# Early low-rank loads in a quantised feed-forward, and expert products ahead of the last base products in two mixtures

## The chip, the cores and the metric

The kernel runs on one core of a Trainium2 chip. The core has five engines with queues of their own: TensorE (PE in the profile, with weight loads apart as PEld), VectorE (DVE), ScalarE (ACT), GpSimd (POOL) and SyncE (SP, which issues the transfers here). The metric is the time of one execution on the device in microseconds (us); lower is better. In the trace a matmul of ordinary 32-bit floats shows as two instructions, one of the type fp32r as one.

## The reference, cut to what matters

Activations are `x` of shape (2, 256, 512), 512 rows in all. Eight sublayers follow each other, each added to `x` after a layer normalisation of it: a state-update layer ("rat": a read, an attention of 16 heads, a write, a small feed-forward, a second write), a quantised feed-forward, a cross attention over 512 context positions, a mixture of experts, and then a second state-update layer, a second mixture, a second cross attention and a last feed-forward. Two of them matter here.

```python
def qlinear(x, q, scale, A, Bm):                 # first feed-forward, three of these
    w = (q - 7.5) * (scale * 0.005)[:, None]
    return einsum('bsh,oh->bso', x, w) + 0.02 * (x @ A @ Bm)
g, u = qlinear(x, gate...), qlinear(x, up...)     # 512 -> 1376, A of rank 32
return qlinear(silu(g) * u, down...)              # 1376 -> 512

base = x @ W_base.T + b_base                      # a mixture: 512 -> 512
probs = softmax(x @ W_router.T)                   # 8 experts, the two largest kept, scaled to sum 1
h = einsum('td,erd->ter', x, A)                   # rank 16 for each expert
return base + einsum('ter,eor,te->to', h, B, w) * scaling
```

## The kernel before, in words

The 512 rows are four tiles of 128 rows; `x`, the normalised `xn` and its transpose lie in SBUF throughout. Each engine runs one program written out by hand, layer after layer, and engines wait on each other by counting semaphores; there is no planner. What is queued on an engine runs in that order, so a wait holds up all behind it.

**The state update that ends the first layer** is `rat_write(0, 1)`. VectorE works through two halves `b` of two tiles each (softplus, decays, inputs, `updated`); `updated` adds the new state to `x` tile by tile (line 1681) and counts `xw_ok`. GpSimd does the skip terms (lines 2040 to 2045, count `ah_ok`), ScalarE the exponentials. At its end VectorE gives `x_ok`.

**The front of the first feed-forward** (`feed0` of each engine). SyncE waits for that `x_ok` (line 452) and issues nine transfers: gAraw, uAraw, two pieces each of gBraw and uBraw, dBraw, dAraw and the scale dsc. They land in buffers that share their place with the buffers of the state update's first half. VectorE normalises the tiles, TensorE turns them (line 498), ScalarE copies the turned tile as `xh` (rounded to fp32r), VectorE makes the rest `xl` (line 1718). Weights and activations are split in such pairs so that fp32r products keep their precision: ScalarE copies gA, uA (after the second `xh`), then dA, gB, uB, dB (lines 1292 to 1295, after all the other transfers), and VectorE or GpSimd subtracts the rounded part from the raw one (gB and uB at line 1727 on VectorE, gA and uA at line 2065, dBlo and dA at lines 2073 and 2074 on GpSimd). TensorE then makes the low-rank product of all 512 columns with gA and uA (line 780); ScalarE copies it out as `ug`, VectorE splits it into `us` (lines 1733 and 1734). The main loop runs over eleven column blocks `f` of 128: sixteen base products (line 793), two products with `us` (line 799), then ScalarE, VectorE (lines 1742 to 1749) and GpSimd (line 2080, the tail `hl`) make the hidden block. Block `f` waits for the VectorE product of block `f - 2`.

**A mixture** (`mixture(k)`, k = 0 and 1). TensorE turns the tiles, makes router logits and the experts' inner products (line 997), then base products of tiles 0, 1 and 2 (line 1003, four chunks each). VectorE meanwhile computes the routing in some twenty small steps (lines 1893 to 1919) and gives `hs`. TensorE turns `hs` (line 1023), makes the base product of tile 3 while ScalarE copies `hsT`, and last the four expert products (line 1006), each of which finishes a tile. Behind the first mixture the second state-update layer takes the tiles one by one in `norm(4)` (line 1484 adds the tile to `x`). TensorE's next entry there is `low_turned`, small weight transposes (lines 509 and 511). Behind the second mixture comes the second cross attention.

**The head of a cross attention.** VectorE adds tiles 0 and 1 (`finished`, line 1772), normalises them and fills the query slots (`high`, `low`), then adds, measures and normalises tile 2, adds tile 3, gives `x_ok`, and only then starts the row maxima (line 1807). TensorE turns the queries (line 872), ScalarE copies them, TensorE makes scores (line 883), which take turns with the maxima; the masks and the second pass of scores follow and wait for all four tiles.

## Time and profile before

| what | value |
|---|---|
| three runs | 853.27, 858.67, 859.34 us (median 858.67) |
| profiled execution | 851.98 us |
| its span, first to last instruction | 850.3 us |
| TensorE busy | 711.2 us (84%) |
| VectorE, ScalarE, GpSimd busy | 518.2, 425.4, 237.1 us |
| mean granted clock of TensorE | 0.872 of 2.4 GHz |

A row of the timeline has the start, the duration, the engine, the line of the kernel, the operation, output <- inputs, the sizes and a count; in brackets stands the engine's idle time ahead of it and what ended that. The chain that ended last is followed back from the last instruction: at each step to what released it. A window row has the length of the stretch, then each engine's busy time and instruction count, the granted clock (1.00 is 2.4 GHz, 0.50 is 1.2 GHz), the share of the DMA engines' time and GB/s.

### The profile page before, as it was taken

Reading aid. Unit: us, or ns where it says so; the run is one execution under the profiler, and the core shown is the slowest. Engines: PE = TensorE matmul, PEld = TensorE weight load, DVE = VectorE, ACT = ScalarE, POOL = GpSimd, SP = SyncE. Lnnn points to the kernel's source line nnn. Section 1 sums busy time; section 2 is a strip of 40 time slices with the busy share of each in tenths; the row PEclk is TensorE's granted clock in tenths of the full one; section 3 lists DMA queues with packets and bytes.
Section 4 is the critical chain, followed back from the end, with each engine's and each line's share of the span. In section 5 each row is a group of like instructions: output and inputs, shape, how many; then the busy total and the mean of one; then the engine's idle time right before and its main releaser. Section 6 shows DMA issues by size and latency. Waiting matters only on the chain.

```text
span 850.3 us, 13518 instructions
## 1 busy us (share of the span) xinstructions
PE 711.2 (84%) x5154; PEld 449.6 (53%) x5154; DVE 518.2 (61%) x1246; ACT 425.4 (50%) x598; POOL 237.1 (28%) x390
## 2 busy tenths in 40 slices
PE   5788674489998999997987856729599999969988
PEld 4664362368673444443666536425244444449976
DVE  5666757665365866663577256583677667653571
ACT  3684635356532776665123763610167866653530
POOL 6124313333520100101530422142101133154920
PEclk9966588599995999999998876959589999989999
DMA  9900000400004000000020000000400011013301
GB/s 225 386 29 2 0 1 0 115 1 1 0 1 128 1 2 2 2 2 1 1 88 1 2 0 1 0 0 1 173 2 2 1 45 45 2 44 117 100 1 50
DMA packets 19304, 33.51 MB, mean 39 GB/s; under 512 B 3124, under 2 KB 12744, under 8 KB 18984
## 3 DMA queue, kind: packets, MB, share of 16 engines
q1 hardware_dynamic: 19240, 32.65, 12.3%
q8 instruction: 41, 0.67, 0.3%
q14 instruction: 23, 0.19, 0.1%
HBM read 31.60 MB, written 1.05 MB: 38 GB/s over the span
## 4 chain that ended last, share of the span: by engine, by line
PE 68%; DVE 18%; ACT 5%; POOL 5%; issue 3%; DMA 1%; SPq 0%; DVEq 0%; POOLq 0%; ACTq 0%
PE ps L895 8%; PE ps L883 8%; PE ps L920 6%; PE ps L1044 5%; PE ps L793 4%; PE ps L872 4%; PE ps L906 4%; PE ps L1003 3%; PE ps L1070 3%; PE ps L834 2%; PE ps L713 2%; PE ps L731 2%; DVE u L1650 1%; PE ps L498 1%; DVE w L1664 1%
## 5 line engine op out<-in xcount | busy, mean ns | idle before, releaser
L1807 DVE CUSTOM_DVE_ANT_0 junk<-ps,mask_q 128x512 bf16<-128x512 f32 x256 | 166.5, 688 | 72.2 <-PE ps L883 71.2
L1366 ACT ACTIVATE px<-ps 128x1024 f32<-128x1024 f32 x128 | 131.0, 1024 | 51.8 <-PE ps L906 48.1
L498 PE MATMUL ps<-identr,xn 128*128 128x128 f32 x128 | 30.5, 389 | 73.6 <-DVE xn L1476 48.8
L883 PE MATMUL ps<-kx,qt 50*128 50x512 f32 x256 | 80.6, 532 | 5.8 <-DVE qst L1807 4.9
L895 PE MATMUL ps<-mask,ident 128*32 128x512 bf16 x1024 | 81.5, 396 | 0.0
L920 PE MATMUL ps<-px,vx 128*32 128x256 f32 x1024 | 78.5, 383 | 0.6 <-ACT px L1366 0.6
L2125 POOL CAST mh<-qst 128x8 fp32r<-128x8 f32 x32 | 7.1, 223 | 218.3 <-DVE qst L1807 218.3
L498 PEld LDWEIGHTS ps<-identr,xn 128*128 128x128 f32 x128 | 21.6, 200 | 82.3 <-DVE xn L1476 53.0
L2183 POOL TENSOR_TENSOR wlo<-wraw,whi 128x448 fp32r<-128x448 f32 (+2 forms) x52 | 56.0, 1124 | 19.8 <-ACT whi L1118 19.8
L906 PE MATMUL ps<-qm,kx 50*128 50x512 f32 x256 | 60.8, 417 | 0.0
L883 PEld LDWEIGHTS ps<-kx,qt 50*128 50x128 f32 x256 | 32.8, 195 | 48.7 <-DVE qst L1807 25.3
L1044 PE MATMUL ps<-whi,xqT 128*128 128x448 f32 x128 | 49.1, 383 | 6.0 <-DVE inter L1944 5.5
L872 PE MATMUL ps<-identr,qst 128*128 128x128 f32 x256 | 44.6, 300 | 7.5 <-DVE qst L1795 4.7
L1044 PE MATMUL ps<-wlo,xqT 128*128 128x448 f32 x128 | 48.4, 378 | 0.0
L2028 POOL TENSOR_SCALAR_AFFINE_SELECT p<-p 128x256 f32<-128x256 f32 x64 | 26.1, 443 | 76.2 <-ACT p L1226 76.2
L872 PEld LDWEIGHTS ps<-identr,qst 128*128 128x128 f32 x256 | 28.6, 148 | 34.8 <-issue 34.7
L920 PEld LDWEIGHTS ps<-px,vx 128*32 128x32 f32 x1024 | 30.7, 111 | 28.0 <-issue 1.5
L895 PEld LDWEIGHTS ps<-mask,ident 128*32 128x32 bf16 x1024 | 15.6, 95 | 47.4 <-issue 46.2
L1118 ACT ACTIVATE xnT<-ps 128x512 f32<-128x512 f32 x24 | 14.3, 597 | 49.2 <-PE ps L498 49.1
L1998 POOL TENSOR_SCALAR ve<-mv 128x1 f32<-128x1 f32 (+2 forms) x48 | 13.4, 279 | 88.1 <-DVE mv L1777 31.3
L1118 ACT ACTIVATE qm<-ps 128x512 fp32r<-128x512 f32 x32 | 19.1, 597 | 30.6 <-PE ps L872 30.6
L1118 ACT ACTIVATE qt<-ps 128x512 fp32r<-128x512 f32 x32 | 19.1, 597 | 29.1 <-PE ps L872 29.1
(303 smaller groups left out, 1555.1 us busy)
## 6 DMA issues: line engine op xcount, KB each, us to landing
wraw<-in_wg SPq DMA_DIRECT2D x4, 896.0 KB, 4.9
wraw<-in_wu SPq DMA_DIRECT2D x4, 896.0 KB, 5.9
mw<-in_mw SPq DMA_DIRECT2D x2, 1552.0 KB, 6.3
wraw<-in_wd SPq DMA_DIRECT2D x4, 768.0 KB, 4.5
gq<-in_gq SPq DMA_DIRECT2D x4, 688.0 KB, 15.0
uq<-in_uq SPq DMA_DIRECT2D x4, 688.0 KB, 18.2
dq<-in_dq SPq DMA_DIRECT2D x3, 768.0 KB, 21.4
mst<-in_maskT SPq DMA_DIRECT2D x4, 512.0 KB, 11.0
```

What stands on the lines that cost most here:

```text
L498: mm = pe.transpose(ps[:, 4 + t, c * P:(c + 1) * P], src[:, t, c * P:(c + 1) * P], ident)
L793: pe.matmul(ps[0:w, 2 * m + f % 2, :], v(n)[:, c, fs], v(part)[:, c, :], start=(c == 0 and p == 0), stop=(c == DC - 1 and p == 1))
L872: mm = pe.transpose(ps[:, 7, p * S + qt * P:p * S + (qt + 1) * P], src, ident)
L883: pe.matmul(ps[:, 4 + h, :], v("qt%d" % (u % 2))[rows(h), p * S + qt * P:p * S + (qt + 1) * P], kx[rows(h), gp, b * S2:(b + 1) * S2], star ...
L895: pe.matmul(ps[rs, 2 * (j % 2) + h, :].rearrange("p (n q) -> p n q", n=2), v("ident3")[:, :], v("mask3")[:, kt * (P // SLOT) + c:kt * (P / ...
L906: mm = pe.matmul(ps[:, 2 * (j % 2) + h, :], kx[rows(h), gp, c:c + P], v("qm%d" % (u % 2))[rows(h), :], start=False, stop=True, skip_group_ ...
L920: mm = pe.matmul(ps[s0:s0 + SLOT, 6, 0:S], vx[:, b * KT + kt, 2 * gp + h, :], v("px%d" % (j % 4))[:, h, p * S:(p + 1) * S], start=(kt == 0 ...
L1044: mm = pe.matmul(ps[:, 2 * m + i % 2, 0:W3], v("xqT")[:, c, t * P:(t + 1) * P], w[:, c * W3:(c + 1) * W3], start=(c == 0 and p == 0), stop ...
L1118: return act.activation(dst, src, ACT.Copy, bias=bias, scale=scale)
L1366: act.activation(v("px%d" % (j % 4))[:, :, :], ps[:, bank:bank + 2, :], ACT.Exp)\
L1807: dve.tensor_tensor_reduce(v("junk")[:, h, :], ps[:, 4 + h, :], v("mask_q")[:, qt, :], 1.0, -3.0e38, ALU.add, ALU.max, qst[:, b * QT + qt, ...
L2183: ins = pool.tensor_tensor(v("wlo%d" % HOME[i])[:, at], v("wraw%d" % (i % WS))[:, at], v("whi%d" % HOME[i])[:, at].bitcast(F32), ALU.subtract)
```

## The change

**First feed-forward.** SyncE issues the nine transfers when the second tile of the state update is written, GpSimd has done the first half's skip terms and TensorE the write's products. ScalarE converts gA, uA, gB and uB ahead of the first transposed tile, and dA and dB behind the fourth. GpSimd makes the rests of gA and uA ahead of the normalisation's roots, and scales only gsc there; dsc, dBlo and dA's rest are made in the main loop ahead of the third block's tail. The low-rank product runs in two halves of 256 columns, the first once three tiles are split, and `ug` and `us` are made by halves. New signals: `gsc_in`, `fd_in`, `fd_ok`, `gs_ok`, `da_ok`; `da_ok` is awaited by ScalarE at the sixth block and by TensorE ahead of the down product.

**Mixtures.** TensorE makes base products 0 and 1, turns `hs`, makes the first chunk of base product 2, then experts 0 and 1, the rest of base product 2, expert 2, base product 3, expert 3.

**Second cross attention.** On VectorE the normalisation of tile 2 moves behind the first maximum, the addition of tile 3 and `x_ok` behind the fourth.

```diff
                   .then_inc(q_in[2].sem, 16)
             sp.wait_ge(*m3_ok(0, 1))
-            sp.dma_start(v("gsc")[:, :, :], a["gsc"]).then_inc(ff_in.sem, 16)
-            sp.wait_ge(*x_ok(0, 1))
+            sp.dma_start(v("gsc")[:, :, :], a["gsc"]).then_inc(gsc_in.sem, 16)
+            sp.wait_ge(*xw_ok(0, 2))
+            sp.wait_ge(*ah_ok(1, 1))
+            sp.wait_ge(*w1_ok(1, 2))
...
                 sp.dma_start(v(n)[3 * R0:4 * R0, :], a[n][0:R0, :]).then_inc(ff_in.sem, 16)
-            sp.dma_start(v("dBraw")[:, :], a["dBraw"]).then_inc(ff_in.sem, 16)
-            sp.dma_start(v("dAraw")[:, :, :], a["dAraw"]).then_inc(ff_in.sem, 16)
-            sp.dma_start(v("dsc")[:, :], a["dsc"].partition_broadcast(P)).then_inc(ff_in.sem, 16)
+            sp.dma_start(v("dAraw")[:, :, :], a["dAraw"]).then_inc(fd_in.sem, 16)
+            sp.dma_start(v("dBraw")[:, :], a["dBraw"]).then_inc(fd_in.sem, 16)
+            sp.dma_start(v("dsc")[:, :], a["dsc"].partition_broadcast(P)).then_inc(fd_in.sem, 16)
...
             def feed0():
                 transposes(2, xn, xn_ok, 1)
 
-                pe.wait_ge(*xhl_ok(0, NT))
                 pe.wait_ge(*al_ok(0, 1))
-                for m, n in enumerate(("gA", "uA")):
-                    for c in range(DC):
-                        for p, part in enumerate(("xh", "xl")):
-                            mm = pe.matmul(ps[:, 5 + 2 * m, :], v(n)[:, c, :], v(part)[:, c, :],
-                                           start=(c == 0 and p == 0), stop=(c == DC - 1 and p == 1))
-                mm.then_inc(la_ok.sem, 1)
+                for b in range(B):
+                    pe.wait_ge(*xhl_ok(0, NT if b else 3))
+                    for m, n in enumerate(("gA", "uA")):
+                        for c in range(DC):
+                            for p, part in enumerate(("xh", "xl")):
+                                mm = pe.matmul(ps[:, 4 + b, m * S:(m + 1) * S], v(n)[:, c, :],
+                                               v(part)[:, c, b * S:(b + 1) * S], start=(c == 0 and p == 0),
+                                               stop=(c == DC - 1 and p == 1))
+                    mm.then_inc(la_ok.sem, 1)
...
                     if f == 0:
-                        pe.wait_ge(*us_ok(0, 1))
-                        pe.wait_ge(*fb_ok(0, 2))
+                        pe.wait_ge(*us_ok(0, B))
+                        pe.wait_ge(*fb_ok(0, 1))
...
                 pe.wait_ge(*lc_ok(0, F0 - 1))
+                pe.wait_ge(*da_ok(0, 1))
                 for f in range(F0):
...
+            def base_product(t, chunks=range(DC)):
+                base = v("mw")[:, 0:DC * D].rearrange("p (c n) -> p c n", c=DC)
+                for c in chunks:
+                    pe.matmul(ps[:, t, :], xnT[:, c, t * P:(t + 1) * P], base[:, c, :], start=(c == 0), stop=False)
+
+            def experts(t):
+                pe.matmul(ps[:, t, :], v("hsT")[:, t * P:(t + 1) * P], v("mB")[:, :], start=False, stop=True)\
+                  .then_inc(base_ok.sem, 1)
...
                 logits(3).then_inc(hl_ps.sem, 1)
                 base_product(0)
                 base_product(1)
-                base_product(2)
                 pe.wait_ge(*hw_ok(k, 1))
                 for t in range(NT):
                     mm = pe.transpose(ps[:, 6, t * P:(t + 1) * P], v("hs")[:, t, :], ident)
                 mm.then_inc(ht_ok.sem, 1)
+                base_product(2, range(0, 1))
+                pe.wait_ge(*hT_ok(k, 1))
+                experts(0)
+                experts(1)
+                base_product(2, range(1, DC))
+                experts(2)
                 base_product(3)
-                pe.wait_ge(*hT_ok(k, 1))
-                for t in range(NT):
-                    experts(t)
+                experts(3)
...
             def feed0():
+                act.wait_ge(*fa_in(0, 16 * 2))
+                for n in ("gA", "uA"):
+                    ins = act_copy(v(n)[:, :, 0:3 * R0], v(n + "raw")[:, :, :])
+                ins.then_inc(ah_hi.sem, 1)
+                act.wait_ge(*ff_in(0, 16 * 4))
+                for n in ("gB", "uB"):
+                    ins = act_copy(v(n)[:, :], v(n + "raw")[:, :])
+                ins.then_inc(fh_ok.sem, 1)
                 for t in range(NT):
                     act.wait_ge(*tr_ok(2, t + 1))
                     act_copy(v("xh")[:, :, t * P:(t + 1) * P],
                              ps[:, 4 + t, :].rearrange("p (c q) -> p c q", c=DC)).then_inc(xnT_ok.sem, 1)
-                    if t == 1:
-                        act.wait_ge(*fa_in(0, 16 * 2))
-                        for n in ("gA", "uA"):
-                            ins = act_copy(v(n)[:, :, 0:3 * R0], v(n + "raw")[:, :, :])
-                        ins.then_inc(ah_hi.sem, 1)
-                act.wait_ge(*ff_in(0, 16 * 8))
-
+                act.wait_ge(*fd_in(0, 16 * 3))
                 for r in (0, 2 * R0):
                     act_copy(v("dA")[:, :, r:r + R0], v("dAraw")[:, :, :])
-                for n in ("gB", "uB", "dB"):
-                    ins = act_copy(v(n)[:, :], v(n + "raw")[:, :])
-                ins.then_inc(fh_ok.sem, 1)
-                act.wait_ge(*la_ok(0, 1))
-                act_copy(v("ug")[:, :, :], ps[:, 5:8:2, :], scale=LRS).then_inc(ug_ok.sem, 1)
+                act_copy(v("dB")[:, :], v("dBraw")[:, :]).then_inc(fd_ok.sem, 1)
+                for b in range(B):
+                    act.wait_ge(*la_ok(0, b + 1))
+                    act_copy(v("ug")[:, :, b * S:(b + 1) * S], ps[:, 4 + b, :].rearrange("p (m q) -> p m q", m=2), scale=LRS)\
+                        .then_inc(ug_ok.sem, 1)
...
-                act.wait_ge(*fb_ok(0, 2))
+                act.wait_ge(*fb_ok(0, 1))
...
+                    if f == 5:
+                        act.wait_ge(*da_ok(0, 1))
                     act_copy(v("di")[:, f, :], v("dq")[:, f, :], bias=-QZERO).then_inc(di_ok.sem, 1)
...
-                dve.wait_ge(*ug_ok(0, 1))
                 us, ug = v("us"), v("ug")
                 mid = slice(R0, 2 * R0)
-                step(dve.tensor_copy(us[:, :, :], ug[:, :, :]))
-                dve.tensor_tensor(us[mid, :, :], ug[mid, :, :], us[mid, :, :].bitcast(F32), ALU.subtract)\
-                   .then_inc(us_ok.sem, 1)
+                for b in range(B):
+                    half = slice(b * S, (b + 1) * S)
+                    dve.wait_ge(*ug_ok(0, b + 1))
+                    step(dve.tensor_copy(us[:, :, half], ug[:, :, half]))
+                    dve.tensor_tensor(us[mid, :, half], ug[mid, :, half], us[mid, :, half].bitcast(F32), ALU.subtract)\
+                       .then_inc(us_ok.sem, 1)
+                dve.wait_ge(*gs_ok(0, 1))
                 for f in range(F0):
                     w = F0W[f]
...
@@ -1837,9 +1856,10 @@
                 low(0, 1)
                 finished(2)
                 measured(2)
-                normalised(2)
-                finished(3)
-                dve.sem_inc(x_ok.sem, 1)
+                if k == 0:
+                    normalised(2)
+                    finished(3)
+                    dve.sem_inc(x_ok.sem, 1)
...
                 for m in range(AHEAD):
                     maxima(m)
+                    if k and m == 0:
+                        normalised(2)
+                    if k and m == AHEAD - 3:
+                        finished(3)
+                        dve.sem_inc(x_ok.sem, 1)
                 for j in range(NJ):
...
             def feed0():
-                norm(1)
                 pool.wait_ge(*ah_hi(0, 1))
                 for n in ("gA", "uA"):
                     ins = pool.tensor_tensor(v(n)[:, :, 3 * R0:4 * R0], v(n + "raw")[:, :, 0:R0],
                                              v(n)[:, :, 0:R0].bitcast(F32), ALU.subtract)
                 ins.then_inc(al_ok.sem, 1)
-                pool.wait_ge(*ff_in(0, 16 * 8))
-                for m in (v("gsc")[:, :, :], v("dsc")[:, :]):
-                    step(pool.tensor_scalar(m, m, QSTEP, None, ALU.mult))
+                norm(1)
+                pool.wait_ge(*gsc_in(0, 16))
+                pool.tensor_scalar(v("gsc")[:, :, :], v("gsc")[:, :, :], QSTEP, None, ALU.mult).then_inc(gs_ok.sem, 1)
                 dA, dB = v("dA"), v("dB")
-                pool.wait_ge(*fh_ok(0, 1))
-                step(pool.tensor_tensor(v("dBlo")[:, :], v("dBraw")[0:R0, :], dB[0:R0, :].bitcast(F32), ALU.subtract))
-                pool.tensor_tensor(dA[:, :, R0:2 * R0], v("dAraw")[:, :, :], dA[:, :, 0:R0].bitcast(F32),
-                                   ALU.subtract).then_inc(fb_ok.sem, 1)
-                pool.wait_ge(*fb_ok(0, 2))
                 for f in range(F0):
                     w = F0W[f]
+                    if f == 2:
+                        pool.wait_ge(*fd_ok(0, 1))
+                        step(pool.tensor_scalar(v("dsc")[:, :], v("dsc")[:, :], QSTEP, None, ALU.mult))
+                        step(pool.tensor_tensor(v("dBlo")[:, :], v("dBraw")[0:R0, :], dB[0:R0, :].bitcast(F32),
+                                                ALU.subtract))
+                        pool.tensor_tensor(dA[:, :, R0:2 * R0], v("dAraw")[:, :, :], dA[:, :, 0:R0].bitcast(F32),
+                                           ALU.subtract).then_inc(da_ok.sem, 1)
                     pool.wait_ge(*hh_ok(0, f + 1))
                     pool.tensor_tensor(v("hl")[0:w, f, :], v("gp")[0:w, f % 2, :], v("hh")[0:w, f, :].bitcast(F32),
                                        ALU.subtract).then_inc(hl_ok.sem, 1)
```

## Rows read from the trace of the kernel before

**Rows 1.** The page: the chain that ended last, by engine.
```profile
PE 68%; DVE 18%; ACT 5%; POOL 5%; issue 3%; DMA 1%; SPq 0%; DVEq 0%; POOLq 0%; ACTq 0%
```

**Rows 2.** The chain from 150 to 185 us: start, duration, what.
```profile
155.13 0.34 SPq L454
...
159.15 7.05 DMA dsc<-in_dsc
...
170.14 1.58 DVE gB L1727
171.73 2.62 DVE uB L1727
```

**Rows 3.** The timeline around the front of the first feed-forward, all engines.
```profile
143.25 0.56 DVE L1681 TENSOR_TENSOR x<-x,w 128x384 f32<-128x384 f32 x1
...
161.42 2.61 DVE L1718 TENSOR_TENSOR xl<-ps,xh 128x512 fp32r<-128x512 f32 x4
...
161.61 0.46 POOL L2065 TENSOR_TENSOR gA<-gAraw,gA 128x128 fp32r<-128x128 f32 x1 [0.68 <-ACT uA L1118]
...
164.09 0.79 PE L780 MATMUL ps<-xh,gA 128*128 128x512 f32 x1 [1.41 <-DVE xl L1718]
...
170.26 2.63 POOL L2073 TENSOR_TENSOR dBlo<-dBraw,dB 32x512 fp32r<-32x512 f32 x1 [2.09 <-ACT dB L1118]
...
176.99 0.50 PE L799 MATMUL ps<-us,gB 128*128 128x512 f32 x1 [3.26 <-DVE us L1734]
```

**Rows 4.** The timeline of the first mixture.
```profile
411.29 10.46 PE L1003 MATMUL ps<-mw,xnT 128*128 128x512 f32 x24
...
413.76 3.87 DVE L1906 TENSOR_SCALAR ve<-ve 128x4 f32<-128x4 f32 x1
...
420.73 0.69 DVE L1919 TENSOR_TENSOR hs<-ps,route 128x512 f32<-128x512 f32 x1
...
422.23 0.60 ACT L1118 ACTIVATE hsT<-ps 128x512 f32<-128x512 f32 x1 [10.06 <-PE ps L1023]
...
425.47 3.60 PE L1006 MATMUL ps<-mB,hsT 128*128 128x512 f32 x8
...
426.60 0.69 DVE L1484 TENSOR_TENSOR x<-x,ps 128x512 f32<-128x512 f32 x1 [4.51 <-PE ps L1006]
...
432.07 0.68 DVE L1484 TENSOR_TENSOR x<-x,ps 128x512 f32<-128x512 f32 x1
```

**Rows 5.** The timeline of the second mixture and the attention's head.
```profile
577.09 10.46 PE L1003 MATMUL ps<-mw,xnT 128*128 128x512 f32 x24
...
582.84 0.69 DVE L1919 TENSOR_TENSOR hs<-ps,route 128x512 f32<-128x512 f32 x1
...
592.39 0.69 DVE L1772 TENSOR_TENSOR x<-x,ps 128x512 f32<-128x512 f32 x1 [8.87 <-PE ps L1006]
...
599.51 1.09 PE L872 MATMUL ps<-identr,qst 128*128 128x128 f32 x4 [4.65 <-DVE qst L1795]
...
601.29 0.80 PE L883 MATMUL ps<-kx,qt 50*128 50x512 f32 x2 [0.69 <-ACT qt L1118]
...
603.28 0.69 DVE L1807 CUSTOM_DVE_ANT_0 junk<-ps,mask_q 128x512 bf16<-128x512 f32 x1 [0.19 <-DVE x L1772]
```

**Rows 6.** Three windows: span, length, engines' busy time, granted clock, DMA.
```profile
172.00:177.00 5.00, 1.74 (x9) 1.08 (x7) 4.86 (x3) 0.99 (x2) 3.05 (x2) 1.00 0.00 0
...
598.00:604.00 6.00, 2.93 (x10) 1.72 (x10) 4.72 (x11) 2.34 (x4) 0.79 (x2) 0.53 0.00 0
...
616.00:622.00 6.00, 6.00 (x37) 2.23 (x36) 2.62 (x8) 2.64 (x3) 0.40 (x2) 0.50 0.00 0
```

**Rows 7.** The timeline: matmuls of 256 columns in the second state update's attention.
```profile
454.88 0.72 PE L602 MATMUL ps<-causal,identr 128*128 128x256 f32 x4
```

**Rows 8.** The timeline of the feed-forward's main loop: product of block 3, start of block 5.
```profile
192.90 0.89 DVE L1749 TENSOR_TENSOR gp<-gp,up 128x512 f32<-128x512 f32 x1
...
194.22 0.39 PE L793 MATMUL ps<-xh,gi 128*128 128x512 f32 x1
```

25 lines of the change are left out of this document (11 added, 14 removed).

## The prediction, made before the change was run

> **What bounds the kernel now.** Read first the page's chain that ended last: TensorE holds 68% of it, VectorE 18% and ScalarE 5% [rows 1]. So a change is worth what it takes out of TensorE's waits, or what TensorE waits for. Then the chain of the one stretch that the first half of the change touches, between the state update and the first feed-forward [rows 2]. It leaves the compute engines: SyncE issues nine loads from 155.13, the last (dsc) lands at 159.15 + 7.05 = 166.20, ScalarE converts five tensors until 170.1, VectorE splits gB and uB until 174.3 and then us. TensorE pays for it: it has its low-rank product from 164.09, finishes the base products of the first column block and then stands 3.26 us before the first product with us at 176.99 [rows 3]. So the late loads cost 3.26 us there, no more: the rest of that chain lies beside TensorE's own work.
>
> Then the two mixtures. In the first, hs is there at 420.73 + 0.69 = 421.42, later than it need be because one VectorE step on four numbers takes 3.87 us; the expert products start at 425.47, and VectorE's first addition, which opens the next layer, follows at 426.60 [rows 4]. In the second hs is there at 583.53, but TensorE is still in its base products; the first addition is at 592.39, TensorE is idle 4.65 us before the first query transpose at 599.51, and the first row maximum of the second cross attention is at 603.28 [rows 5]. The windows show the clock at its upper level (1.00, 2.4 GHz) through the 3.26 us wait, and at its lower (0.50, 1.2 GHz) some 15 us into that attention [rows 6].
>
> **Part 1, the front of the first feed-forward.** The loads' gate moves from the end of the state update to the second written tile, 143.25 + 0.56 = 143.81 [rows 3], 11.3 us earlier; all nine should have landed by 166.2 - 11.3 = 154.9. SyncE's queue holds nothing else until the cross attention. The five conversions take 166.2 to 170.1, 3.9 us, and fit on ScalarE before the first transposed tile. VectorE's split of gB and uB (4.2 us now, 3.2 at the 1.58 of gB, the one not held up) comes straight after xl, at 164.0, and is over by 167.2. us, made whole between 171.73 + 2.62 = 174.35 and 176.95 [rows 2, 3], is made in halves of 1.3 us. TensorE may start after three of the four xl operations, 161.42 + 3 x 0.65 = 163.4 instead of 164.09. From 164.09 to the wait it works 9.64 us (176.99 - 3.26 - 164.09); the same from 163.4 ends at 173.05.
>
> The low-rank product is now 32 matmuls of 256 columns, not 16 of 512. Below it costs nothing more (same columns); above, at the 0.72 / 4 = 0.18 us of four 256-column matmuls at high clock [rows 7], about 0.065 us more than half of a 512-column one (0.23) for the thirteen or so that run at high clock: 0.9 us. I take 0.2, since every other row of long matmuls goes by columns. So 173.25. The last half of us: low-rank end near 169.4, a copy of 0.6, the split of 1.3 and some 0.3 between engines, 171.6. That leaves 1.6 us of cover; if it is gone, up to 3.26 us come back. Gain 176.99 - 173.25 = 3.75 us.
>
> Against it: two GpSimd subtractions of 0.46 us (gA, uA) [rows 3] move from beside xl into the state update, where VectorE's chain sets the end. GpSimd's dBlo ran from 170.26 to 172.89, and uB on VectorE, 2.62 against gB's 1.58, shows what it costs when two such operations meet [rows 2, 3]. Bounds 0 and 0.92; I take 0.7, nearer to what that row shows. The Trainium skill ("SBUF — State Buffer", Who interferes with whom) says that a VectorE instruction with two SBUF inputs and a GpSimd one that reads SBUF shut each other out for a whole instruction; by that rule it would be the full 0.92, and the trace agrees with its direction.
>
> GpSimd's dsc, dBlo and dA steps move into the block loop. Two of them would lie between its tails of the second and third block; VectorE's product there ends at 192.90 + 0.89 = 193.79, and TensorE needs it at 194.22 [rows 8]. That is 0.43 us of slack per block, against a GpSimd operation of at most 2.63 us beside it: cost between 0 and 2.2 us once. The product of that row already runs beside one of GpSimd's tails, so I take 0. New waits (gs_ok on VectorE, da_ok on TensorE and on ScalarE at the sixth block) guard work done long before; behind the last stand the remaining conversions of di. Net of part 1: -3.75 + 0.7 = **-3.05 us**.
>
> **Part 2, the first mixture.** One base instruction takes 10.46 / 24 = 0.43 us [rows 4]. Two tiles (sixteen) end at 411.29 + 6.9 = 418.2; then TensorE waits for hs until 421.42, 3.2 us that a third tile fills now. hsT is copied by 422.23 + 0.60 = 422.83, 1.4 us after hs; the transposes and two base instructions fill this. Experts 0 and 1 run from 422.9 to 424.6, and the first addition comes 1.13 us after the first expert starts, at 424.0, 2.6 earlier. But then: six base instructions to 427.2, expert 2 to 428.1, eight to 431.5, expert 3. The fourth addition follows at 431.5 + 1.13 = 432.6, against 432.07 now. The next layer needs all four tiles, and its five small weight transposes, now in TensorE's gaps, queue behind expert 3. Bounds: -2.6 (only the first tile counts) and +3.3 (TensorE's own end, 425.47 + 3.60 = 429.1, becomes 432.4); I take **+0.7 us**, near the fourth addition's 0.5.
>
> **Part 3, the second mixture and the attention behind it.** hs is there at 583.53, two base tiles end at 577.09 + 6.9 = 584.0, so TensorE never waits. Experts start 1.4 later, 585.4, the first addition is at 586.5 instead of 592.39: -5.9. All of VectorE's and GpSimd's steps to the query slots move with it: ready at 599.5 - 5.9 = 593.6 [rows 5]. TensorE has the same 40 instructions and four transposes, dense until 577.09 + 17.2 + 0.45 = 594.75, and turns the queries at once. Now turn to scores takes 1.78 us, and scores 0.80, at low clock. Behind a dense stretch I expect about a third less, and the first maximum at 596.6 (597.4 if the clock is low): -6.7. VectorE's normalisation of tile 2 moves behind that maximum and delays the second by some 0.3; tile 3's addition falls where VectorE waits for a transpose. Bounds -4.8 (the turn alone) and -7; I take **-6.4 us**. Behind it the attention is TensorE's and carries the shift to the end.
>
> **The sum.** -3.05 + 0.7 - 6.4 = -8.75, say -8.7 us. The profiled execution took 851.98 (span 850.3 and 1.7 around it), so it would take 843.3. The three runs have 853.27, 858.67 and 859.34, median 6.7 above the profiled one; on that median the forecast is 858.67 - 8.7 = **850.0**, a gain of 1.0%.
>
> **Rivals.**
> - The clock falls in the new 3.2 us wait of the first mixture. For: after the 4.65 us [rows 5] the window has 0.53 [rows 6]. Against: through the 3.26 us it was at 1.00 [rows 6]. If some 4 us of the work behind run at half speed, 2 to 4 us are lost: 853. Chance 0.12. The Trainium skill ("TensorE: Matmul & The Clock Gate", Part 1) has the low level as the default that activity releases, which speaks for this rival without saying when.
> - The other side: it falls there and stays low to the end of the mixture, as it stays at 0.50 through a full 6 us window [rows 6]. The work after hs (24 instructions and transposes, 10.8 us) doubles: +10.8 - 8.7 = +2.1, 860.8. It decides from about 8.7 us of lost time, 20 instructions at half speed. Chance 0.05, 0.01 of it over 1% slower; 0.02 more is left for a slowdown that I don't see.
> - Part 1 gives nothing: the loads or the port hold up the state update, or us is late again. For: two engines share work there that had a stage to itself. Against: 1.6 us of cover. -8.7 + 3 = -5.7: 853. Chance 0.07.
> - The change doesn't bring the second attention forward: its first maxima are a chain of three engines, and only the turn's 4.8 us count. For: scores and maxima wait on each other, so each link has its own delay. Against: VectorE is ready before TensorE. -7.1: 851.6. Chance 0.07.
> - More than forecast: in the slower of the three runs the 3.26 us wait cost the clock too, and 2 to 4 us go with it: 847. Against: the profiled execution shows none of it. Chance 0.11.
>
> **How the numbers follow.** The forecast has 0.56; with part 1 between -3.75 and -2.1, part 2 between 0 and 1.5 and part 3 between -7 and -5.9 its own range is 848 to 852. About 1% (8.6 us) is what a measurement tells from no change, and the forecast sits on that line: half of its 0.56 and the last rival make 0.40 for faster (0.28 + 0.11, rounded up), the rest of the forecast and the other rivals 0.57 for the same, 0.03 for slower. The range takes in the profiled execution's level below (843.3) and the losing rivals above, 842.5 to 857.
>
> **What would show it.** TensorE's wait before its first product with us gone; its first base block beginning some 0.7 us before the old distance from the last xl; four VectorE operations of the state update longer by 0.7 in all; in the first mixture TensorE idle some 3.2 us, experts 0 and 1 ahead, the fourth addition half a microsecond later against the logits; in the second, no wait of 4.65 us before the query transposes, and the first maximum about 19.5 us after the base products' start instead of 26.2. Wrong would be: a TensorE clock of 0.50 behind the first mixture's wait, a wait at f = 4 or 5 for GpSimd's tail, or a second attention that takes longer by what it starts earlier.

## The result, and the profile after

| kernel | median, us | executions | range, us | ratio to before (95%) |
|---|---|---|---|---|
| changed, first time | 847.72 | 4 | 844.15 to 851.70 | 0.986 (0.982 to 0.991) |
| changed, second time | 849.86 | 6 | 846.28 to 852.27 | 0.989 (0.985 to 0.994) |
| changed, third time | 848.25 | 6 | 844.49 to 853.86 | 0.988 (0.984 to 0.992) |
| before, beside them | 859.0, 858.19, 858.73 | 4, 11, 17 | 853.3 to 865.5 | 1 |

The change is worth 1.1% to 1.4%, 8 to 11 us between medians. The pair of profiled executions shows less: 851.98 and 844.15 us, spans 850.3 and 842.4, 7.9 us. Executions of one kernel side by side lie up to 11 us apart, and in the profiles TensorE's clock falls at other places in each; so the stages are compared, not the totals. The profiled execution of the kernel before was a favourable one: 851.98 us is less than any of its timed runs beside these three (853.27 to 865.45).

The page's chain that ended last, changed kernel: the DMA's 1% of [rows 1] is gone, the other shares are the same within 1%. TensorE still holds most of it:
```profile
PE 69%; DVE 18%; POOL 5%; ACT 5%; issue 3%; DVEq 0%; POOLq 0%; ACTq 0%
```

The timeline of the changed kernel's front, against [rows 2, 3]:
```profile
142.45 0.56 DVE L1697 TENSOR_TENSOR x<-x,w 128x384 f32<-128x384 f32 x1
143.03 0.34 SPq L461 DMA_DIRECT2D gAraw<-in_gA  x1
148.29 2.11 DVE L1680 TENSOR_TENSOR w<-pr,gg 128x384 f32<-128x384 f32 x2
149.22 0.76 POOL L2089 TENSOR_TENSOR gA<-gAraw,gA 128x128 fp32r<-128x128 f32 x1
150.43 1.09 DVE L1685 TENSOR_TENSOR x<-x,xn 128x768 f32<-128x768 f32 x1
161.02 2.61 DVE L1734 TENSOR_TENSOR xl<-ps,xh 128x512 fp32r<-128x512 f32 x4
163.04 0.55 PE L788 MATMUL ps<-xh,gA 128*128 128x256 f32 x1 [0.77 <-DVE xl L1734]
170.09 0.68 DVE L1752 TENSOR_TENSOR us<-ug,us 32x512 fp32r<-32x512 f32 x1
172.51 0.39 PE L808 MATMUL ps<-us,gB 128*128 128x512 f32 x1
```
The loads begin at 143.03 instead of 155.13, the last us ends at 170.77, and the first product with us, at 172.51, has no bracket: TensorE didn't wait. The price stands in the third and fifth line: the VectorE operations beside GpSimd's rests took 1.85 and 0.96 us before. Of the two instructions in the third line only the second has grown. The timeline of narrower windows has them apart, first before, then changed:
```profile
149.09 1.38 DVE L1664 TENSOR_TENSOR w<-pr,gg 128x384 f32<-128x384 f32 x1
150.40 0.55 DVE L1664 TENSOR_TENSOR w<-pr,gg 128x384 f32<-128x384 f32 x1
```
```profile
148.29 1.38 DVE L1680 TENSOR_TENSOR w<-pr,gg 128x384 f32<-128x384 f32 x1
149.59 0.80 DVE L1680 TENSOR_TENSOR w<-pr,gg 128x384 f32<-128x384 f32 x1
```

The first mixture, against [rows 4], and a window of the stretch behind hs:
```profile
406.79 7.03 PE L1000 MATMUL ps<-mw,xnT 128*128 128x512 f32 x16
...
409.25 3.81 DVE L1931 TENSOR_SCALAR ve<-ve 128x4 f32<-128x4 f32 x1
411.24 1.81 POOL L2042 MEMSET vs<- 128x2048 f32 x1
...
416.91 1.11 PE L1031 MATMUL ps<-identr,hs 128*128 128x128 f32 x4 [3.09 <-DVE hs L1944]
...
420.82 0.69 DVE L1500 TENSOR_TENSOR x<-x,ps 128x512 f32<-128x512 f32 x1 [3.30 <-PE ps L1003]
...
429.33 0.69 DVE L1500 TENSOR_TENSOR x<-x,ps 128x512 f32<-128x512 f32 x1 [2.23 <-PE ps L1003]
```
```profile
417.00:421.00 4.00, 4.00 (x10) 2.19 (x11) 0.70 (x5) 1.00 (x3) 0.00 (x0) 0.64 0.00 0
```
TensorE stands 3.09 us before the transposes of hs, and behind that its clock is down (0.64 in the window, so mostly the lower level, 0.50). The fourth addition comes 22.54 us after the base products' start; it was 20.78. Above it stands the cause of the wait: VectorE's step on four numbers ends at 413.06, just as GpSimd's second fill ends (413.05).

The second mixture, against [rows 5]:
```profile
576.03 7.03 PE L1000 MATMUL ps<-mw,xnT 128*128 128x512 f32 x16
...
581.76 0.69 DVE L1944 TENSOR_TENSOR hs<-ps,route 128x512 f32<-128x512 f32 x1
...
585.42 0.69 DVE L1791 TENSOR_TENSOR x<-x,ps 128x512 f32<-128x512 f32 x1 [2.96 <-PE ps L1003]
...
593.73 0.60 PE L882 MATMUL ps<-identr,qst 128*128 128x128 f32 x4
...
595.55 0.69 DVE L1826 CUSTOM_DVE_ANT_0 junk<-ps,mask_q 128x512 bf16<-128x512 f32 x1 [1.57 <-PE ps L893]
```
No wait before the transposes of hs, none before the query transposes, which run at the upper clock (0.60 instead of 1.09 us); the first maximum 19.52 us after the base products' start instead of 26.19.

### The profile page after: what moved, and what is told of

Read it like the earlier page. It is cut to its first block, busy times and chain, and to the rows that moved or that the text cites. A ratio compares the mean times of both kernels' runs of the same rounds, so it can differ in the third digit from the quotient of the medians.

```text
span 842.4 us, 13553 instructions
## 1 busy us (share of the span) xinstructions
PE 707.9 (84%) x5170; PEld 448.2 (53%) x5170; DVE 517.4 (61%) x1248; ACT 425.4 (51%) x599; POOL 236.2 (28%) x390
## 4 chain that ended last, share of the span: by engine, by line
PE 69%; DVE 18%; POOL 5%; ACT 5%; issue 3%; DVEq 0%; POOLq 0%; ACTq 0%
PE ps L905 8%; PE ps L893 8%; PE ps L930 7%; PE ps L1056 5%; PE ps L802 5%; PE ps L882 4%; PE ps L916 4%; PE ps L1082 3%; PE ps L1000 3%; PE ps L844 2%; PE ps L720 2%; PE ps L738 2%; POOL p L2053 1%; DVE u L1666 1%; DVE qks L1603 1%
## 5 line engine op out<-in xcount | busy, mean ns | idle before, releaser
L505 PE MATMUL ps<-identr,xn 128*128 128x128 f32 x128 | 28.6, 373 | 71.5 <-DVE xn L1492 46.6
L2023 POOL TENSOR_SCALAR ve<-mv 128x1 f32<-128x1 f32 (+2 forms) x48 | 13.4, 279 | 82.7 <-DVE mv L1502 30.2
```

Of the source, the lines that this page charges most:

```text
L505: mm = pe.transpose(ps[:, 4 + t, c * P:(c + 1) * P], src[:, t, c * P:(c + 1) * P], ident)
```

## The experiments

Each run left a profile. This table has the distances between the same events in all of them, read off the timelines, in us. Front: last write of the state update's first half to the first product with us. Main: from there to the first mixture's logits. Mix: base products' start to the fourth addition in the first mixture. Next: logits of the first mixture to the first 256-column product of the second state update's attention (Mix lies inside it). Att: from there to the second mixture's logits. Tail: base products' start in the second mixture to the end. Total: that write to the end; what lies ahead of the write is the same code in all, and takes 140.8 to 148.0 us. That alone makes spans a poor gauge: of the 5.4 us between the spans of changed and r1 (842.4 and 847.8) 5.0 lie there. So the expectations that name a span are read by these distances too.

| kernel | Front | Main | Mix | Next | Att | Tail | Total |
|---|---|---|---|---|---|---|---|
| before | 33.74 | 229.15 | 20.78 | 48.74 | 115.67 | 273.21 | 707.05 |
| before again (r2) | 34.51 | 232.10 | 20.77 | 51.62 | 118.44 | 272.03 | 713.88 |
| changed | 30.06 | 229.07 | 22.54 | 52.17 | 115.72 | 266.37 | 699.95 |
| changed again (r1) | 30.22 | 228.90 | 22.57 | 52.37 | 115.83 | 266.45 | 700.36 |
| changed, third (r3) | 30.22 | 232.42 | 22.55 | 52.32 | 115.79 | 266.46 | 703.78 |
| e1 first mixture old | 30.23 | 228.85 | 20.77 | 51.88 | 116.39 | 266.44 | 700.38 |
| e2 second mixture old | 30.08 | 229.07 | 22.56 | 52.20 | 115.73 | 273.38 | 707.02 |
| e3 front old | 34.46 | 232.07 | 19.70 | 52.03 | 115.61 | 266.59 | 707.28 |
| e4 seven products in the wait | 30.16 | 232.39 | 23.91 | 54.93 | 116.52 | 266.49 | 707.09 |
| e5 fills late | 29.89 | 228.95 | 17.89 | 48.70 | 115.67 | 266.38 | 696.14 |
| e8 rests late | 30.01 | 228.93 | 22.55 | 52.40 | 119.24 | 266.40 | 703.58 |
| e9 before, front filled | 34.97 | 226.92 | 20.77 | 51.83 | 116.35 | 273.43 | 710.08 |
| e10 three products, old attention head | 30.16 | 232.37 | 21.10 | 52.08 | 121.85 | 265.47 | 707.34 |
| b1 fills and rests late | 29.91 | 232.43 | 17.90 | 48.87 | 115.79 | 266.64 | 700.21 |

**One part undone.** In e1 the first mixture has its old order:
```diff
                 base_product(0)
                 base_product(1)
+                if k == 0:
+                    base_product(2)
...
+                if k == 0:
+                    base_product(3)
+                    pe.wait_ge(*hT_ok(k, 1))
+                    for t in range(NT):
+                        experts(t)
+                else:
```


> The changed kernel with the old order in the first mixture alone. Spans of the profiled execution; the changed kernel has 842.4 us, the one before 850.3. Theory A: the new order of the first mixture is a loss here, because TensorE stands 3.09 us before the transposes of hs and then works at its lower clock: the fourth addition comes 1.8 us earlier again, and some of the 1.7 us that the projections of the next layer lose at low clock comes back too: span 838.9 to 840.6. Rival B: the loss is my forecast's half microsecond, the rest chance: 841.7 to 842.4. Rival C: the order does help the first tile and the next layer: 843 or more.


Locally theory A: Mix goes back from 22.54 to 20.77. But of the 1.8 us only 0.3 is left at the attention (Next 51.88 against 52.17), and nothing at the end (Total 700.38 against 699.95). The span, 845.7, would be rival C's, but 2.9 us of it lie ahead of the write. The median is 849.73 us beside 860.38 for the kernel before (so too for e2, e3 and e5), ratio 0.987 (0.984 to 0.991). The low clock of the next layer falls on other work instead. So undoing the first mixture's order alone is worth nothing at the end, which is what rival B had expected.

In e2 the same condition reads `k == 1`, and VectorE's head of the second attention is the old one.


> The changed kernel with the old order in the second mixture and in VectorE's head of the second cross attention. Theory A: the whole step from the base products' start to the second maximum, 6.5 us, is this edit's, and nothing later takes it back: span 848.9. Rival B: only TensorE's idle time of 4.65 us before the query transposes counts, and the rest is the clock of that execution: 847.1. Rival C: the attention behind it takes the shift up somewhere: 845 or less.


Theory A: Tail is 273.38 against 266.37 to 266.46, 7.0 us, and Total 707.02 (span 850.2, of which 0.7 lie ahead of the write). The old picture is back, wait and all:
```profile
592.12 0.69 DVE L1799 TENSOR_TENSOR x<-x,ps 128x512 f32<-128x512 f32 x1 [8.87 <-PE ps L1003]
...
599.24 1.09 PE L882 MATMUL ps<-identr,qst 128*128 128x128 f32 x4 [4.65 <-DVE qst L1822]
...
603.00 0.69 DVE L1834 CUSTOM_DVE_ANT_0 junk<-ps,mask_q 128x512 bf16<-128x512 f32 x1 [0.19 <-DVE x L1799]
```
Median 854.78 us, ratio 0.993 (0.990 to 0.996).

e3 is the kernel before with the new mixtures and attention head.


> The kernel before with the mixtures and the head of the second cross attention as changed; the front of the first feed-forward is the old one. Theory A: the front is worth 3.7 us and its gain goes straight through to the end: span 846.1. Rival B: part of the front's 3.7 us is given back in the main loop or the first cross attention: 843 to 845. Rival C: the two parts work on each other through the clock (the later start of the first mixture changes where the clock falls): more than 1.5 us away from 846.1.


The span was 851.9, 5.8 away from 846.1 (3.6 by Total): rival C, though not for the reason that it gave. Not only Front is longer (34.46): Main is 232.07, and the windows show the clock fallen behind the wait for us, ahead of the first mixture. (Mix is short because the base products start late against hs here.) Median 854.16 us, ratio 0.994 (0.990 to 0.997): about half of the change's gain is left without the front.

**The old front, looked at again.** r1 and r2 are the two kernels, unaltered.


> The changed kernel once more, unaltered, with more rounds beside the kernel before: how much of the gain is there whatever execution is looked at. Theory A: the gain is the sum of three local steps (front -4.5 with VectorE's chain up to it, first mixture +1.8, second mixture and attention -6.6) and a low spell of TensorE's clock in the second state-update layer that falls on other work in each execution; the distances between stages outside that spell are those of the first profile within 0.2 us, ratio 0.985 to 0.993. Rival B: the distances themselves differ between executions by more than 1 us, and the stage table of one profile says little.


Theory A: all stages are those of the first profile within 0.2 us. The third profile, r3 below, does not keep to that: its Main is 3.4 us longer, with the same code.


> The kernel before once more, unaltered, for a second profile of it. Theory A: in the first profile the wait of 3.26 us in the front left the clock up, but that was luck: with the old front in the third experiment the clock fell behind this wait and cost 2.9 us on the way to the first mixture. So in some executions of the kernel before it falls there too, and these are 3 us longer between the first product with us and the first mixture (229.2 us in the first profile, 232.1 in the experiment). Rival B: that fall belongs to the third experiment's own code, and the distance here is 229.2 again; one profile with 229.2 doesn't decide it.


The clock did fall. A window of 4 us behind the first product with us in the first profile of the kernel before, in the second, and in the changed kernel:
```profile
177.00:181.00 4.00, 4.00 (x17) 3.29 (x18) 2.02 (x3) 2.24 (x4) 0.00 (x0) 1.00 0.00 0
```
```profile
177.20:181.20 4.00, 3.97 (x10) 3.13 (x11) 1.91 (x3) 2.23 (x4) 0.00 (x0) 0.57 0.00 0
```
```profile
172.50:176.50 4.00, 4.00 (x19) 3.25 (x18) 2.01 (x3) 2.24 (x4) 0.00 (x0) 1.00 0.01 4
```
And from the second profile the last load, in the chain of waits, and TensorE's wait, in the timeline:
```profile
158.72 7.73 DMA dsc<-in_dsc
```
```profile
177.23 0.50 PE L799 MATMUL ps<-us,gB 128*128 128x512 f32 x1 [4.16 <-DVE us L1734]
```
The load took 7.73 us instead of 7.05, so the wait was 4.16 instead of 3.26, and in the 4 us behind it TensorE did 10 matmuls instead of 17. In e3 it is the same with 7.88 and 3.99 us. Main was a poor gauge, though: it is 232.4 in four profiles with the new front too, where a fall comes some 56 us later, in the down products. From the first product with us to the last (the second of the eleventh block) the timelines have 42.01 us in the first profile, 43.57 in r2 and e3, and 41.90 to 41.93 with the new front: the fall behind the wait costs 1.6 us, not the 2.9 that the expectation put on it.

e9 fills that wait in the kernel before, and moves the fills of the first mixture behind hs:
```diff
                     if f == 0:
+                        for i in range(14):
+                            pe.matmul(ps[:, 1, :], v("gi")[:, i % DC, 0:P], v("xh")[:, i % DC, :], start=True, stop=True)
                         pe.wait_ge(*us_ok(0, 1))
...
                 if k == 0:
+                    pool.wait_ge(*hw_ok(0, 1))
                     rat_pads(1)
```


> The kernel before with two additions. First, fourteen further 512-column products (0.23 us each, 3.2 us, thrown away) in the front of the first feed-forward, ahead of the wait for us: they fill TensorE's wait, which was 3.26, 3.99 and 4.16 us in the three profiles with the old front. Theory A: it is this wait that costs the clock (it fell behind the two longer ones, 2.9 us lost up to the first mixture): no fall behind the filled one, 229.1 us from the first product with us to the first mixture's logits, though that product comes as late as ever (15.6 to 16.3 us behind the first xl); and the median of the runs is 1 to 3 us under that of the kernel before. Rival B: the clock falls there whatever TensorE does: 232.1 in this profile or in many of the runs, median unchanged. Second, GpSimd's fills behind hs, in the old order of the first mixture: theory A: hs comes 3.6 us earlier but TensorE is in its base products until then, so the fourth addition stays 20.8 us behind the base products' start; rival B: it comes 1 us or more earlier, and the fills alone are worth something.


TensorE's wait in the timeline, and the window behind it:
```profile
175.79 0.50 PE L801 MATMUL ps<-us,gB 128*128 128x512 f32 x1 [1.49 <-DVE us L1736]
```
```profile
175.80:179.80 4.00, 4.00 (x17) 3.29 (x18) 2.01 (x3) 2.24 (x4) 0.00 (x0) 1.00 0.02 4
```
Theory A in both. Here the load took 8.49 us, the longest of four, and us came later than ever (Front 34.97); yet with 1.49 us of idle time left the clock stays up, 42.03 us to the last product with us. It is one profile, and the unfilled kernel had one like it (3.26 us, 42.01). Main came out 2.2 us under the expected 229.1, since the low spell in the first cross attention was shorter; that is not explained. The median is 856.01 us against 858.73, ratio 0.996 (0.994 to 0.999), so the kernel with both additions is slightly faster. Mix is 20.77: hs earlier is worth nothing in the old order. That leaves the useless work in the wait as the likely cause; it was not run alone.

**The first mixture's wait.** e4 and e10 put products into it, which are thrown away (7 in e4, 3 in e10); e10 also has VectorE's old attention head:
```diff
                 base_product(1)
+                if k == 0:
+                    for i in range(3):
+                        pe.matmul(ps[:, 7, :], xnT[:, i % DC, 0:P],
+                                  v("mw")[:, 0:DC * D].rearrange("p (c n) -> p c n", c=DC)[:, i % DC, :],
+                                  start=True, stop=True)
                 pe.wait_ge(*hw_ok(k, 1))
```


> The changed kernel with seven further 512-column products into an unused bank in the first mixture, between base products 1 and the transposes of hs; they are thrown away and fill TensorE's wait of 3.09 us (7 x 0.43 = 3.0 us). Theory A: the wait cost the clock, and the clock cost 1.1 to 1.3 us of the first mixture's 1.8: no fall behind it, the fourth addition 21.2 to 21.5 us after the base products' start instead of 22.54 (20.78 in the old order). Rival B: the clock falls all the same, or the 1.8 us are the order's own: 22.5.


The design missed: the seven products were 14 instructions, 6.0 us, twice the wait. Mix is 23.91; the clock stayed up.


> The changed kernel with three instead of seven further products in the first mixture's wait: each of them is two instructions of 0.43 us in the trace, which the run with seven had not reckoned with, so that they took 6.0 us and overran the wait by 2.9. Theory A: with 2.6 us of the 3.1 filled the clock stays up, and the fourth addition comes 21.2 us behind the base products' start (22.54 in the changed kernel, 20.78 in the old order). Rival B: 22.5. And VectorE's old order in the head of the second cross attention: theory A: the normalisation of tile 2 and the addition of tile 3 end 0.45 us after the time at which the first maximum now starts, and the moved normalisation costs as much between the second and the third maximum, so the first maximum comes 20.0 instead of 19.5 us behind the base products' start and the end is the same within 0.2. Rival B: that edit carries 1 us or more of part 3.


```profile
424.43 0.66 PE L1036 MATMUL ps<-identr,hs 128*128 128x128 f32 x4 [0.41 <-DVE hs L1943]
...
435.52 0.69 DVE L1505 TENSOR_TENSOR x<-x,ps 128x512 f32<-128x512 f32 x1 [2.23 <-PE ps L1003]
```
```profile
424.40:428.40 4.00, 3.97 (x12) 1.94 (x13) 2.01 (x6) 1.01 (x3) 0.00 (x0) 1.00 0.00 0
```
Theory A: idle 0.41 us instead of 3.09, the clock at 1.00 instead of 0.64, and Mix 21.10. e3 bears it out without a filler: the base products start later against hs there, and TensorE's wait is 1.58 us.
```profile
426.48 0.66 PE L1021 MATMUL ps<-identr,hs 128*128 128x128 f32 x4 [1.58 <-DVE hs L1927]
```
```profile
427.00:431.00 4.00, 4.00 (x12) 1.67 (x11) 1.97 (x5) 1.01 (x3) 0.22 (x1) 1.00 0.00 0
```
The clock stays up, and from the end of hs to the fourth addition it is 11.14 us in e3, 11.15 in e10, and 12.48 to 12.68 in the five profiles where the clock fell. So of the 1.76 us that the new order costs there about 1.3 are the clock's and 0.4 the order's. As to the attention head, the first maximum came 20.27 us behind the base products' start (20.0 expected), 0.76 later; the third maximum instruction 0.35 later. Tail is 265.47, but its start ran at another clock (the logits took 5.41 us up to the base products instead of 6.57), as in r2, which has the old order all through and 272.03. That pair is 6.56 apart, the other (273.21 and 266.37) 6.84: VectorE's reordering carries about 0.3 us by this one pair, the rest is TensorE's order. Total (707.34) is spoilt by Att: the clock was at 0.50 from 482.3 to 536.7 us of that profile, against 498.5 to 525.6 in the first of the changed kernel.

**The cause of the wait.** e5 is the changed kernel with GpSimd's wait for hs of e9.


> The changed kernel with GpSimd's fills of the next layer's slots (3.51 and 1.81 us in the first mixture) put behind hs. Theory A: they are what makes VectorE's step on four numbers take 3.81 us; without it that step takes 0.2, hs is ready some 3.6 us earlier, TensorE no longer waits before the transposes, its clock stays up, and the fourth addition comes 4.3 us earlier against the base products' start; with the projections at the upper clock too another 1.7: span 836.4 to 838.1. Rival B: the step takes as long without the fills, TensorE's wait stays: 842.4. Rival C: the fills, later now, hold up GpSimd's roots or VectorE's normalisation of the next layer, and half of it is lost again: 839 to 841.


```profile
410.21 0.17 DVE L1931 TENSOR_SCALAR ve<-ve 128x4 f32<-128x4 f32 x1
...
413.48 0.69 DVE L1944 TENSOR_TENSOR hs<-ps,route 128x512 f32<-128x512 f32 x1
414.23 3.51 POOL L2041 MEMSET qks<- 128x4096 f32 x1 [5.36 <-DVE hs L1944]
414.61 0.60 PE L1031 MATMUL ps<-identr,hs 128*128 128x128 f32 x4
...
425.64 0.69 DVE L1500 TENSOR_TENSOR x<-x,ps 128x512 f32<-128x512 f32 x1 [2.22 <-PE ps L1003]
```
Theory A for the mixture: the step takes 0.17 us, hs is 3.64 us earlier against the base products, TensorE doesn't wait, Mix is 17.89 (4.65 less). The next layer gives 1.2 of it back, so Next is 48.70 against 52.17 and Total 696.14 against 699.95; the further 1.7 didn't come. The span, 839.9, is in rival C's range (838.6 without the 1.3 us that lie ahead of the write), but the late fills hold nothing up: from the fourth addition to the 256-column product it is 25.66 us here, and 25.61 to 25.70 in e1, e3, e4 and e10, which have them early. It is 24.42 to 24.44 where the clock had already fallen in the mixture: the fall comes later, and that is the 1.2. Median 845.70 us, ratio 0.982 (0.978 to 0.986).

These windows are Next in before, e1, changed and e5; the clock is the third number from the end:
```profile
406.14:454.88 48.74, 42.14 (x216) 30.22 (x216) 32.19 (x95) 14.28 (x30) 19.26 (x23) 0.95 0.11 39
```
```profile
404.40:456.28 51.88, 44.27 (x216) 31.69 (x216) 31.87 (x95) 14.39 (x30) 19.24 (x23) 0.92 0.10 36
```
```profile
401.58:453.75 52.17, 43.77 (x216) 30.81 (x216) 32.37 (x95) 14.03 (x30) 19.23 (x23) 0.92 0.10 36
```
```profile
402.60:451.30 48.70, 43.64 (x216) 31.22 (x216) 28.85 (x95) 14.15 (x30) 19.12 (x23) 0.92 0.11 39
```
At the same clock, 0.92, the old order (e1) has 51.88, the new one 52.17, and the new one with hs in time 48.70. The 48.74 of the kernel before stand at 0.95, a clock that none of the other profiles has there.

**The rests of gA and uA.** e8 moves `norm(1)` back ahead of them on GpSimd.


> The changed kernel with GpSimd's two rests of gA and uA put behind its normalisation roots again, so that they lie beside xl as before. Theory A: they are what lengthens VectorE's operations at the end of the state update: these go back to 0.92 and 0.96 us, the distance from the last write to the first xl from 18.57 to 18.17 us, and TensorE's low-rank product, which needs the rests, starts as early after the first xl as now (2.0 us), since they end about 1 us into xl: gain 0.4 us. Rival B: the distance stays 18.57, or the rests now hold TensorE up by more than 0.4 us.


```profile
151.16 1.85 DVE L1680 TENSOR_TENSOR w<-pr,gg 128x384 f32<-128x384 f32 x2
153.04 0.96 DVE L1685 TENSOR_TENSOR x<-x,xn 128x768 f32<-128x768 f32 x1
...
162.97 0.46 POOL L2090 TENSOR_TENSOR gA<-gAraw,gA 128x128 fp32r<-128x128 f32 x1
163.38 0.64 POOL L2090 TENSOR_TENSOR uA<-uAraw,uA 128x128 fp32r<-128x128 f32 x1
163.63 2.61 DVE L1734 TENSOR_TENSOR xl<-ps,xh 128x512 fp32r<-128x512 f32 x4
```
The two operations are as before to the hundredth, so the rests were the cause. From the write to the first xl it is 18.31 us (18.57 changed, 18.17 before): 0.26 of the expected 0.4. Front is 30.01, inside the 29.89 to 30.23 of the profiles that have the rests early, so a gain at TensorE isn't shown.

**Both together.** r3 is the changed kernel again; b1 has the edits of e5 and e8.


> The changed kernel, unaltered, on the same chip as the two kernels beside it. As in the first two profiles: 700 us from the last write of the state update's first half to the end (699.95 and 700.36), unless the clock falls in the second state-update layer's attention, which adds 2.7 to 3.5; ratio to the kernel before 0.985 to 0.993.

> The changed kernel with GpSimd's fills behind hs in the first mixture and its rests of gA and uA behind the normalisation's roots. Theory A: both gains add: fourth addition 17.9 us behind the base products' start instead of 22.5, of which 1.2 go again on the way through the second state-update layer's projections, and 0.2 in the front: 695.9 us from that write to the end (696.14 with the fills alone), 3.5 to 4.5 us under the changed kernel beside it, ratio to the kernel before 0.980 to 0.985. Rival B: the low spell of the clock behind the first mixture takes all of it back: no difference from the changed kernel.


r3 has the ratio that was expected; its Total is 703.78, and the 3.8 us over the first profile come from a fall in Main, not in the attention. b1 has 700.21 instead of 695.9 for the same reason. Against r3 (Main 232.4 in both) its Total is 3.57 us less, as theory A has it: 3.45 in Next, 0.31 in Front. The medians are 845.56 (844.20 to 846.64) and 848.25, ratios 0.984 (0.981 to 0.987) and 0.988 (0.984 to 0.992). The intervals overlap, so the runs alone don't tell b1 from r3. Next does: 48.70 and 48.87 in the two profiles with hs in time, 52.02 to 54.93 in the eight with the new order and early fills. So e5 or b1 is the version to keep.

## Why the prediction was right, and where it wasn't

The forecast of 850.0 us lies 0.1 to 2.3 us from the three medians, and the range holds all of them. In the first pair of profiles Front gives -3.68, Next +3.43 and Tail -6.84; the rest changes by 0.1 at most, and 0.8 us lie ahead of the changed code: 7.9 together. That this lies so near to -8.7 is luck in part: about 3 us of the +3.43 belong to the favourable clock of that one execution of the kernel before. An estimate from the stages below, without that favour, gives -3.7 to -5.9 for the front, +0.2 to +0.6 for the first mixture and -6.8 to -7.0 for the second, together -9.9 to -12.7. By it all three terms were somewhat too careful; the medians show 8.3 to 11.3.

- **Part 1, the front (-3.05 forecast, -3.68 measured).** The step was right in kind. TensorE starts 2.02 us behind the first xl instead of 2.67 (0.7 forecast); the 32 products of 256 columns cost nothing (low-rank product and first block 9.47 us instead of 9.64; I had added 0.2), as each took 0.21 us at low and 0.117 at high clock; the cover of us was 1.74 us (1.6 forecast); no later wait came in the block loop. The port cost 0.39 us on two operations, where I took 0.7 from a row in which one GpSimd operation met a longer VectorE one. The Trainium skill ("SBUF — State Buffer", Who interferes with whom) says that one of the two fully blocks the other. The trace agrees, but 0.92 doesn't follow, since the one that is shut out waits only for what is left of the other: w's second instruction takes 0.80 instead of 0.55 us, x 1.09 instead of 0.96, and GpSimd's two rests 0.76 instead of 0.46. w's first takes 1.38 in both kernels, as it meets GpSimd's last skip step in both.
- **What part 1 left out.** The forecast took the wait of one execution, 3.26 us, for the wait. It is 3.26, 4.16 and 3.99 us with loads of 7.05, 7.73 and 7.88 us, and behind the longer two the clock falls for another 1.6. In r2 the old front is so 4.3 + 1.6 = 5.9 us longer than the new one, not 3.7. The new front takes the load off the path: Front is 29.9 to 30.2 in all ten profiles that have it. This was my rival "more than forecast", which had 0.11 and whose reason stood in the text. It is a likely reason why the gain between medians (8.3 to 11.3) exceeds that of the profiled pair; that isn't shown, since the code ahead of the change varies too.
- **Part 2, the first mixture (+0.7 forecast, +1.76 measured at the fourth addition).** The step that failed is "through the 3.26 us it was at 1.00": from one wait behind which the clock stayed up I concluded that a 3.2 us wait is safe. The rival that it falls there happened in each of the five profiles with that wait left open (changed, e2, e8, r1, r3); it is also what the prediction named as a sign of being wrong. It cost 1.3 to 1.5 us in the mixture instead of 2 to 4, and 1.2 of that came back in the next layer, where the clock otherwise falls for longer. The order itself cost 0.3 to 0.4 us, about the 0.5 that the working gave. What I hadn't foreseen is the next layer, which took another 1.7 in the first pair (Next 52.17 against 48.74), where the low spell fell on the projections. It isn't the order's doing as far as the profiles show: with the old order Next is 48.74, but also 51.62, 51.88 and 51.83, and at the same clock (0.92) the new order's 52.08 to 52.40 are 0.2 to 0.6 us more.
- **Part 3 (-6.4 forecast, -6.84 measured, 7.0 by e2).** The distance from base products to first maximum was forecast at "about 19.5" and is 19.52. The third maximum instruction takes the delay of the moved normalisation: it comes 1.07 us behind the second, and 0.67 in e10 without the move, so 0.4 (0.3 forecast). I had credited VectorE's reordering with nothing of its own, and e10 bears that out to about 0.3.

So the signs and steps were right. Part 2 missed a fall of the clock that I judged from one execution, and was saved by the next layer, which gave most of it back; part 1 was undersized for the same reason.

## What to carry to other kernels

An order that hides one engine's tail pays only where the operand is ready in time: the same edit gave 7.0 us in the second mixture and none in the first, where hs came some 3 us late. With hs in time it gave 3.1 there too (Next 48.70 in e5 against 51.83 in e9, which has the old order and the same late fills). Look first at what makes the operand late; here it was a fill on another engine that could be issued 5 us later without holding anything up. And a wait of TensorE that depends on a load should be priced over several executions: its length, and what the clock does behind it, differ.

## What the runs showed of the hardware

- A VectorE TENSOR_SCALAR on 128x4 numbers took 3.61 to 3.87 us beside GpSimd's two fills (2.47 in r2 and 2.30 in e3, where it started later) and 0.17 without; in every profile with early fills it ended with the second fill and didn't slip in between the two. The reductions and TENSOR_TENSOR steps just ahead of it, beside the same fill, took 0.18 to 0.19 us, as without it. The Trainium skill ("SBUF — State Buffer", Who interferes with whom) names such a step's two-port mode as what locks GpSimd out or is locked out for a whole instruction; the rows agree, and here the lock held for what was left of two.
- The meetings at the end of the state update, in the changed kernel, fit turns of whole instructions: 148.12 + 1.15 (GpSimd's skip step), 148.29 + 1.38 (w), 149.22 + 0.76 (gA), 149.59 + 0.80 (w), 149.95 + 0.76 (uA), 150.43 + 1.09 (x). Each that starts beside another is longer than alone by what that one still had to run, less some 0.14 us. Alone they take 0.55 us (w, by its second instruction in the kernel before), 0.46 (gA and uA) and 0.96 (x).
- TensorE's clock fell to its lower level behind idle times of 2.90 (e8), 2.94 (r1), 2.99 (r3) and 3.09 us (changed, e2) in the first mixture and of 3.99 and 4.16 us in the front. It stayed at 1.00 through 3.26 us in the front [rows 6], and through 1.58 (e3), 1.49 and 0.41 us: idle time alone doesn't sort them.
- The same code at the same place ran at either level in different executions: Att is 115.6 to 116.5 us in eleven profiles and 118.4, 119.2 and 121.9 in three, Main 226.9 to 232.4, with old and new fronts. What decides it stays open.
